# Causal attention scores on two halves of TensorE's rows, with two masked copies of the queries in place of four

### What does this kernel compute?

```python
qkv = x @ W_attn + b_attn
q, k, v = jnp.split(qkv, 3, axis=-1)          # 16 heads, D = 8
q = apply_p_rope(q, positions, D)
k = apply_p_rope(k, positions, D)
attn = jnp.einsum('bhqd,bhkd->bhqk', q, k) / scale
attn = jnp.where(causal_mask, attn, jnp.finfo(attn.dtype).min)
attn = jax.nn.softmax(attn, axis=-1)
y = jnp.einsum('bhqk,bhkd->bhqd', attn, v)
y = y.transpose(0, 2, 1, 3).reshape(B, T, C)
return y @ W_proj + b_proj
```

### What does the change do?

Heads 0 and 1 of a group lie in rows 0 to 63 of the turned tiles, heads 2 and 3 in rows 64 to 127. A matmul of scores or maxima now takes only the 64 rows of its head's half, so each half has to be cleared of one other head instead of three: there are two masked copies of the queries (heads 0 and 2 in one, 1 and 3 in the other), both for the maxima (qmT) and for the scores (qT). A score pair is now one head of each half, heads (0, 2) and then (1, 3), so its two matmuls use different rows; their mask matmuls (bf16, all 128 rows) follow behind both. Maximum units go through the heads in the order 0, 2, 1, 3. `weigh` reads the exponentials by the new order. Bank 7 is kept from maxima for 6 units, not 8, behind a turn of queries.

```diff
+HEADS_BY_SIDE = (0, 2, 1, 3)
+PARTS_OF = [(j, h, part) for part in GO for j in range(OWN) for h in HEADS_BY_SIDE]
...
-JOB_UNITS = {"q": 8, "acc": 4}
+JOB_UNITS = {"q": 6, "acc": 4}
...
-        qmT = sb("qmT", [P, NG, HG, QW], F32R)
-        qT = sb("qT", [P, 2, HG, QW], F32R)
-        own = sb("own", [P, HG])
+        qmT = sb("qmT", [P, NG, 2, QW], F32R)
+        qT = sb("qT", [P, 2, 2, QW], F32R)
+        own = sb("own", [P, 2])
...
-                    for h in range(HG):
-                        copied = nc.scalar.activation(qmT[:, which, h], src[:, 0:QW], ACT.Identity, scale=own[:, h:h + 1])
+                    for v in range(2):
+                        copied = nc.scalar.activation(qmT[:, which, v], src[:, 0:QW], ACT.Identity, scale=own[:, v:v + 1])
...
-                for h in heads:
-                    nc.scalar.activation(qT[:, n % 2, h], ps[:, MISC, 0:QW], ACT.Identity,
-                                         scale=own[:, h:h + 1]).then_inc(S["c_q"], 1)
+                for v in some:
+                    nc.scalar.activation(qT[:, n % 2, v], ps[:, MISC, 0:QW], ACT.Identity,
+                                         scale=own[:, v:v + 1]).then_inc(S["c_q"], 1)
...
-                    if job and job[0] == "q":
-                        out_q(job[1], (2 * (s % 2) + pair,))
+                    if job and job[0] == "q" and s % 2 == 0:
+                        out_q(job[1], (pair,))
...
-                mm = nc.tensor.matmul(out[:, 0:width], qmT[:, n, h, P * j:P * (j + 1)],
-                                      kT[:, n, 512 * part:512 * part + width], start=True, stop=not last,
+                side = slice(P // 2 * (h // 2), P // 2 * (h // 2 + 1))
+                mm = nc.tensor.matmul(out[:, 0:width], qmT[side, n, h % 2, P * j:P * (j + 1)],
+                                      kT[side, n, 512 * part:512 * part + width], start=True, stop=not last,
...
                 for a in range(2):
-                    out = ps[:, 2 * SCORE_ROOM[unit] + a, :]
-                    mm = nc.tensor.matmul(out[:, off:QW], kT[:, n, P * kt:P * (kt + 1)], qT[:, n % 2, 2 * pair + a, off:],
-                                          start=True, stop=True, skip_group_check=True)
-                    if kt >= OWN0:
-                        mm = nc.tensor.matmul(out[:, off:off + P], K.identb[:, :], cmask[:, 1, :],
-                                              start=False, stop=True, skip_group_check=True)
+                    side = slice(P // 2 * a, P // 2 * (a + 1))
+                    mm = nc.tensor.matmul(ps[:, 2 * SCORE_ROOM[unit] + a, off:QW], kT[side, n, P * kt:P * (kt + 1)],
+                                          qT[side, n % 2, pair, off:], start=True, stop=True, skip_group_check=True)
+                if kt >= OWN0:
+                    for a in range(2):
+                        mm = nc.tensor.matmul(ps[:, 2 * SCORE_ROOM[unit] + a, off:off + P], K.identb[:, :],
+                                              cmask[:, 1, :], start=False, stop=True, skip_group_check=True)
...
-                                          pr[:, step % 4, h, off:], start=(kt == 0), stop=(kt >= OWN0),
+                                          pr[:, step % 4, 2 * (h % 2) + h // 2, off:], start=(kt == 0), stop=(kt >= OWN0),
...
-            "own": (r // SLOT == np.arange(HG)[None, :]).astype(f), "rope2_c": by_tile(c2),
+            "own": (r // SLOT % 2 == np.arange(2)[None, :]).astype(f), "rope2_c": by_tile(c2),
```

More of the change, by code:

```diff
@@ L1588 @@
 PROLOGUE_BANKS = 6
-PARTS_OF = [(j, h, part) for part in GO for j in range(OWN) for h in range(HG)]
+HEADS_BY_SIDE = (0, 2, 1, 3)
+PARTS_OF = [(j, h, part) for part in GO for j in range(OWN) for h in HEADS_BY_SIDE]
 MAX_BASE = [len(PARTS_OF) * n for n in range(NG + 1)]
@@ L2012, in _, with out_q @@
                 out_turned(t)
-            def out_q(n, heads):
+            def out_q(n, some):
                 past(act, S["c_st"], 2 * KEY_BASE[n - 1] if n else 0)
                 act.wait_ge(S["c_q_tp"], n + 1)
-                for h in heads:
-                    nc.scalar.activation(qT[:, n % 2, h], ps[:, MISC, 0:QW], ACT.Identity,
-                                         scale=own[:, h:h + 1]).then_inc(S["c_q"], 1)
+                for v in some:
+                    nc.scalar.activation(qT[:, n % 2, v], ps[:, MISC, 0:QW], ACT.Identity,
+                                         scale=own[:, v:v + 1]).then_inc(S["c_q"], 1)
             def exps(n, kt, pair):
@@ L2039, in _ @@
             K.bring_table(nc, ACT.Exp)
-            out_q(0, range(HG))
+            out_q(0, range(2))
             for s, (n, kt) in enumerate(KEY_STEPS):
@@ L2112, in wait_free @@
                 else:
-                    pe.wait_ge(S["c_q"], HG * (m + 1))
+                    pe.wait_ge(S["c_q"], 2 * (m + 1))
             def turn_queries(n):
@@ L2147, in score_pair @@
                 if kt == 0:
-                    pe.wait_ge(S["c_q"], HG * n + 2 * pair + 2)
+                    pe.wait_ge(S["c_q"], 2 * n + pair + 1)
                 if SCORE_ROOM[unit] == 2:
```

### What did one profiled run look like?

The page is one execution under the profiler, slowest core; times in us unless marked ns, Lnnn a source line. Parts: engine busy times, 40 slices in busy tenths (PEclk is TensorE's granted clock), DMA queues, the critical chain, the costliest instruction groups (busy, mean ns, idle before and its releaser), DMA issues. The chain is left out here.

```text
span 712.4 us, 15933 instructions; the slowest of 8 cores (703.3 to 712.4 us)
## 1 busy us (share of the span) xinstructions
PE 664.5 (93%) x5873; PEld 461.2 (65%) x5873; DVE 494.1 (69%) x1117; ACT 479.7 (67%) x1282; POOL 217.2 (30%) x160
## 2 busy tenths in 40 slices
PE   4998999999989989998999989999999898999997
PEld 1435888876644478887667966556555556676575
DVE  3896788775559858887667799878777202943853
ACT  1978988884378889987832575656666882654652
POOL 0896455221529513442143530000000001610600
PEclk9999999999999999999999999999999999888888
DMA  5602333334010033332000600000000000231210
GB/s 136 208 0 61 91 91 91 91 110 134 0 31 0 16 104 92 91 90 76 17 1 19 154 5 1 0 1 1 1 1 1 1 1 1 60 89 29 67 31 11
DMA packets 27308, 35.72 MB, mean 50 GB/s; under 512 B 8456, under 2 KB 15840, under 8 KB 26592
## 3 DMA queue, kind: packets, MB, share of 16 engines
q1 hardware_dynamic: 27232, 34.71, 17.4%
HBM read 14.58 MB, written 0.20 MB: 21 GB/s over the span
## 5 line engine op out<-in xcount | busy, mean ns | idle before, releaser
L1909 DVE TENSOR_REDUCE c_mparts<-c_ps 128x1 f32<-128x512 f32 (+2 forms) x192 | 115.0, 651 | 22.7 <-PE c_ps L2131 14.7
L2030 ACT ACTIVATE c_ks<-c_ps 128x768 f32<-128x768 f32 (+2 forms) x128 | 94.2, 772 | 47.8 <-PE c_ps L2153 38.7
L1101 ACT ACTIVATE sS<-ps,mx 128x128 f32<-128x128 f32 x304 | 107.2, 381 | 20.1 <-DVE mx L745 19.9
L558 POOL TENSOR_TENSOR ta<-qk,rc 128x1024 f32<-128x1024 f32 x32 | 75.6, 2362 | 109.2 <-DVE tb L389 92.6
L745 DVE TENSOR_REDUCE mx<-ps 128x4 f32<-128x512 f32 x76 | 49.1, 686 | 46.4 <-PE ps L1305 46.4
L1230 PE MATMUL ps<-wqkv,sS 128*128 128x512 f32 x152 | 75.0, 622 | 4.4 <-DMA qks<-in_k_scale 2.9
L2131 PE MATMUL c_ps<-c_kT,c_qmT 128*128 128x512 f32 (+2 forms) x192 | 76.1, 428 | 1.9 <-ACT c_kT L1970 0.7
L2153 PE MATMUL c_ps<-c_qT,c_kT 128*128 128x384 f32 (+2 forms) x256 | 68.9, 358 | 3.9 <-ACT c_ks L2030 2.0
L1101 ACT ACTIVATION_READ_ACCUMULATOR sS<-ps,mx 128x1 f32 x304 | 66.7, 219 | 0.0
L2153 PEld LDWEIGHTS c_ps<-c_qT,c_kT 128*128 128x128 f32 x256 | 45.1, 190 | 20.6 <-ACT c_ks L2030 16.7
L1230 PEld LDWEIGHTS ps<-wqkv,sS 128*128 128x128 f32 x152 | 27.8, 197 | 42.9 <-issue 38.6
(11 more groups left out here) (205 smaller groups left out, 1519.0 us busy)
## 6 DMA issues: line engine op xcount, KB each, us to landing
vs<-v SPq DMA_DIRECT2D x38, 256.0 KB, 2.4
ve<-v SPq DMA_DIRECT2D x76, 128.0 KB, 2.4
wqkv<-in_wqkv SPq DMA_DIRECT2D x4, 768.0 KB, 5.5
rc<-in_rope_cc SPq DMA_DIRECT2D x2, 1024.0 KB, 10.1
rs<-in_rope_s SPq DMA_DIRECT2D x2, 1024.0 KB, 13.0
w<-in_w SPq DMA_DIRECT2D x4, 341.0 KB
x_tok<-in_x SPq DMA_DIRECT2D x4, 256.0 KB, 8.3
ta<-in_local_mask SPq DMA_DIRECT2D x1, 1024.0 KB, 6.5
```

The costliest lines, as they stand in the source:

```text
L558: nc.gpsimd.tensor_tensor(by_head(ta[:, i % 2]), by_head(qk[:, i]), rc[:, i].rearrange("p z a d -> p z (a d)").rearrange("p z (o d) -> p z ...
L1101: nc.scalar.activation(prob[:, slot(i), s, :], ps[:, score_bank(i, z), j * P:(j + 1) * P], ACT.Exp, bias=mx[:, p, s:s + 1], accum_out=rsum ...
L1909: nc.vector.tensor_reduce(mparts[:, n % 2, HG * j + h, part:part + 1], ps[:, MAX_BANK[unit], 0:width], AX_X, ALU.max).then_inc(S["c_max"], 1)
L2030: nc.scalar.activation(pr[:, step % 4, 2 * pair:2 * pair + 2, off:], ps[:, room:room + 2, off:QW], ACT.Exp, scale=float(D2) ** -0.5).then_ ...
```

### What were the times without the change?

| | us |
|---|---|
| time, median of 3 (lowest, highest) | 708.42 (708.24, 709.56) |
| profiled execution's own time | 714.22 |
| span of its slowest core, core 1 | 712.4 |
| spans of all cores | 703.3 to 712.4 |
| busy on core 1: TensorE, VectorE, ScalarE, GpSimd | 664.5, 494.1, 479.7, 217.2 |
| maximum reductions (L1909, VectorE), 192 of 651 ns | 115.0 |
| exponentials (L2030, ScalarE), 128 of 772 ns | 94.2 |
| maximum matmuls (L2131), 192 of 428 ns | 76.1 |
| score matmuls (L2153), 256 of 358 ns | 68.9 |

### What did the forecast say?

The prediction took TensorE's fixed order, VectorE close behind, to bound the causal stage while maxima are left, then ScalarE. Savings of 12, 3 and 1 us sum to 16 us, giving 692 us, range 683 to 704.

### Faster or slower?

Run time went up by 1.9%.

The changed kernel is slower by about 1.9%: 722.0 us (721.41 to 725.14) where the kernel before took 708.99 us (708.24 to 709.78) beside it, a ratio of 1.0186 with a 95% interval of 1.0147 to 1.0225. The forecast was 692 us.

A forecast was written before the change was run, and what follows sets the result against it.

The forecast's parts named there:

- the sum of the change of shape: Between scores and mask matmuls: a change of array shape was the only thing said to be added, with no time given.
- The step that held: side by side: Score pairs in the causal stage: two matmuls run together, a pair holding TensorE 0.20 us instead of 0.36.
- the first 22 laps: Causal laps with maxima left: 14 us from pairs, 2 us from overlapping maxima, counted as 12 us for bank waits.
- the last ten: Laps from 555 us, said to be paced by ScalarE: its idle 3.2 of 20 us shrinks by perhaps half, 3 us.
- The copies: Halved masked query copies: save ScalarE time that is mostly off the path, counted as 1 us.
- The rival: Shape changes empty the array, or denser work brings the last part's lower clock earlier: about 712 us; slower 0.05.

### Why was the prediction wrong?

The forecast was 692 us and the kernel took 722.0, against 709.0 before.

**Main cause.** TensorE's granted clock fell to half, 1.2 GHz, inside the causal part, once the matmuls of the maxima used 64 rows. From the first maximum to the last weigh each core spent 14 to 41 us at half clock, before the change 3.4 us or less. On the slowest core this cost 14.8 us: 4.2 us in the first group's maxima (37.8 us, where a core at full clock took 33.6) and, as an estimate, 10.6 us in the laps: they took 156.2 us, and at full clock 145.6. The 145.6 is the 148.3 us of the core with the least half-clock time, less 2.7 us for its two slowed laps, which took 7.58 and 5.09 us where the laps in the same place of the group before took 5.87 and 4.15. With all 128 rows used again and the new order kept, half-clock time was back at 3.4 us or less and the ratio to the kernel before at 1.0029 in place of 1.0186. With 64 rows in the scores alone it also stayed at 3.4 us or less; with 64 rows in the maxima alone it was 7 to 51 us a core. With full-array matmuls put among the first group's maxima the clock stayed full there on all eight cores. By the Trainium skill, "TensorE: Matmul & The Clock Gate", section "What's actually happening", the clock gate follows how busy the engine has been. By the profile's records TensorE was not less busy here, so these records alone do not tell when the clock falls. On core 0, in the same 10 us, it was busy for 9.47 us before the change and for all 10.00 after it, and then the clock fell; the last row is what followed:

```profile
407.80:417.80 10.00, 9.47 (x72) 7.67 (x71) 8.61 (x18) 8.38 (x17) 1.43 (x1) 1.00 0.15 31
```
```profile
407.80:417.80 10.00, 10.00 (x59) 6.47 (x57) 7.30 (x15) 6.65 (x13) 1.44 (x1) 1.00 0.12 24
417.80:434.90 17.10, 17.10 (x59) 9.20 (x58) 14.65 (x24) 7.75 (x14) 6.43 (x3) 0.50 0.00 1
```

What the records do not show is how full the array is: each matmul of the maxima now covers half the rows, two of them can run wholly side by side, and a change of height leaves a gap. The runs do not part the half rows from the thinner stream of work that side by side and the gaps make of them. Gaps alone are not enough: with full-array matmuls put between, changes of height came every 0.42 to 0.44 us and the clock stayed full.

**The step that failed first: the sum of the change of shape.** The forecast said that nothing was added but a change of array shape between scores and mask matmuls, and gave it no time in the sum; it also left the first group's maxima as they were. A fall of the clock had no term in the sum either. The change of shape costs 0.12 us each way, from a maximum matmul to its mask (0.44 for 0.32 us) and from the mask to what follows (0.16 for 0.04). The maxima have masks too, 48 of them, which that sentence passed over, 12 in each group, and in the first group transposes on 128 rows stand between them, where two maxima and four transposes went from 0.90 to 1.19 us. A square of four kernels sizes it. With masks, the laps took 151.1 us on 128 rows and 148.3 on 64; without masks, 147.9 and 136.4. So 64 rows were worth 11.5 us in the laps without masks and 2.8 us with them, about 5.5 with the 2.7 us of half clock taken off. The first group's maxima paid as well, 33.6 us for 31.0, and 31.4 without masks. The Trainium skill, "TensorEngine Tiling (Array Packing)", section "Key Properties", says that changing the tiling mode drains the engine; these runs agree, at 0.12 us beside a mask of 128 columns and near 0.2 us between matmuls of 512.

**The step that held: side by side.** Two matmuls of a score pair do share TensorE. The forecast had a pair fall from 0.36 to 0.20 us of TensorE's time; it held it for 0.28, half of the saving. Maxima share it as well, two on different halves inside 0.50 us. Laps without masks fell from 5.26 to 4.93 and from 4.77 to 4.33 us, and the last ones from 3.49 to 3.15. The forecast counted 12 us for the first 22 laps and 3 us for the last ten. The two kernels without masks differ by 11.5 us in the laps, 7.3 of it in the first 22, counted from weigh to weigh, and 3.9 in the last ten. The mechanism was right, the sum of its worth, 15 us, about a third too large, and its price missing. One reading of the last ten laps was off: the forecast had ScalarE set their pace, but in the row that it read TensorE was busier, 18.63 of 20 us against 16.77, and so there was a little more to win than it said.

**The copies.** The forecast gave 1 us to the halved copies of the queries. ScalarE's work in the first stage fell from 20.5 to 17.2 us, and the stage got no shorter: VectorE set it before, busy for 30.3 of 31.0 us. That 1 us was not there.

**The rival.** The forecast named a way to end on the other side: changes of shape that empty the array, or a lower clock, with 712 us, and it gave "slower" a chance of 0.05. The changes of shape took back most of what the overlap gave, though not more than that, and a lower clock did the rest. The forecast looked for the clock in the wrong place and the wrong direction: it expected denser work that would bring on the 0.81 clock of the last part. What came was thinner work and half clock in the middle, and the 0.81 clock stayed away in the profiled execution: the last part took 111.8 us on the slowest core, not 121.8. That gave 10 us back, and is why the spans differ by only 7.2 us while the two causal stages grew by 13.5 on the slowest core. The profiled execution of the kernel before was slower (714.22 us) than its timed ones (708.24 to 709.78), so the 13 us between the medians need not have the same split. The other executions have no trace, but each core's mean clock bears the cause out: in all four of the changed kernel every core had 0.947 to 0.987, while in the 30 executions of the kernel before that the ratios of the experiments rest on no core was below 0.965 and about a third were above 0.99.

**At full clock** the change would have come out about even: 2.6 us lost in the first group's maxima against 4.0 us won in the laps (145.6 for 149.6 us). With 128 rows the new order, pairs and bank rule cost the laps 1.6 us; if they cost as much with 64, the half rows alone were worth 5.5 us there.

**Open.** Why the clock falls on some cores and in some laps and not in others; what half rows do to it apart from the thinner stream of work; and what brings the 0.81 clock of the last part, which in the eight profiles stood on 0, 2, 4, 6 or all 8 cores and not in step with the change.

### What carries over to other kernels?

Before halving the rows of a matmul, list every neighbour in TensorE's order that keeps another height (masks, transposes) and charge each change of height: 0.12 to 0.2 us here, against 0.08 us won by a pair of 384 columns side by side. A neighbour that already had another shape, as the 32-column `weigh` here, added nothing. The saving is real in runs of same-height matmuls and is gone where they alternate. Then ask what the array's thinner work does to the granted clock, and read the clock in the windows of the changed stage on every core before any other explanation: the slowest core sets the time.

### What did the runs show of the hardware?

- The granted clock went with rows, or with the thinner stream of work that half rows make, and not with whether the records show TensorE busy. With maxima on 64 rows the clock of core 0 fell to half right behind 10 us in which TensorE was busy throughout; with the same order on 128 rows a core that was busy for 27.02 of 31.0 us kept 1.00; and a stage with 64-row and 128-row matmuls alternating without a pause had 1.00 on all eight cores.
- Half clock comes in short stretches that hit cores of one program differently: 14 us on one core, 41 us on five. A kernel that waits for its slowest core pays for the worst one.
- With 64 rows in the maxima alone and 128 in the scores, laps without masks took 6.05 us at full clock, with the two swapped 5.55, with 64 in both 4.93, and before the change, with 128 in both, 5.26. Half of a change can cost more than the whole: mixed heights pay at every neighbour.
- Where the 0.81 clock of the last part stood, it stood on pairs of cores (0 and 1, 2 and 3, 4 and 5, 6 and 7) in each of the eight profiles, and cost 8.2 us of some 112 (120.0 for 111.8 us).
